# Experts held in SBUF with products by token, and half-precision pairs for the large products of a kernel's second half

### What is the reference?

```python
Q = jnp.einsum('btd,hkd->bthk', x, W_Q) + b_Q        # K and V likewise, 1024 features each
scores = jnp.einsum('bqhk,bshk->bhqs', Q, K) / jnp.sqrt(jnp.asarray(d_head, x.dtype))
out_h = jnp.einsum('bhqs,bshk->bqhk', jax.nn.softmax(scores, axis=-1), V)
x = x + jnp.einsum('bqhk,hdk->bqd', out_h, W_O) + b_O
...
top_vals, idx = jax.lax.top_k(scores, K)             # K = 2 of E = 8 experts, scores = softmax(xt @ gate_w.T)
xs = xt[:, None, :] * weights[:, :, None]
for e in range(E):
    mask = (idx == e).astype(x.dtype)
    h = jax.nn.silu(jnp.einsum('tkd,hd->tkh', xs, w1[e]) + b1[e])
    x2 = jnp.einsum('tkh,dh->tkd', h, w2[e]) + b2[e]
    x3 = jnp.einsum('tkd,hd->tkh', xs, w3[e]) + b3[e]
    y = y + jnp.sum(x2 * x3 * mask[:, :, None], axis=1)
z = jax.nn.silu(xt @ sw1.T) * (xt @ sw2.T) @ sw3.T    # shared expert, 512 features
```

### What was edited?

**Pairs in the second part.** The weights `w2` are loaded in six pieces into two staging areas and split in place: ScalarE writes the half-precision part (`hi_part`), VectorE the remainder (`lo_part`), both as steps of `joined`. The turned rows (`xt5`, `xt6`), the attention outputs (`o5`) and the shared expert's gate (`h`) are likewise split: ScalarE copies to half precision, then VectorE subtracts. The products with `w2` then go through `product` or `by_feature_pair`, three half-precision products in place of one float32 product. The value bias leaves the attention outputs; its product with the output projection is made once, by 24 products (`row_ps`), and added to that projection's bias row. The transposes of the probabilities move from the second half of a tile to its first.

**Resident experts.** All eight experts' weights are loaded once, seven by ScalarE's queue at the start of the second part and the last by SyncE's near its end, and their biases, repeated over the partitions, by one transfer. The expert tiles take them by an address read from `tile_at` on TensorE and VectorE (`value_load`). Only 128 rows are loaded for a tile. The products are by token (the rows are stationary, 256 weight columns move), still float32: two for `w1`, two for `w3`, two for `w2`. So the gate `h7` is what has to be transposed (with a copy, `ht7`), and the result needs no transposes. Biases are now added by VectorE. The next tile's rows are turned within the older half of the turn.

The orders of "between", "second" and "third" are new. The core of the diff:

```diff
+        def by_feature_pair(pe, dst, weight, act, chunks):
+
+            for i, oc in enumerate(chunks):
+                last = product(pe, dst[:, i * P:(i + 1) * P], [((weight[0][:, kc, oc * P:(oc + 1) * P], weight[1][:, kc, oc * P:(oc + 1) * P]),
+                                                                (act[0][:, kc], act[1][:, kc])) for kc in range(C)])
             return last
...
     "second": dict(
-        tensor=("oooyyyyyoyoyyoyyoo"),
+        tensor=("ooyyyoyoyyyyyoyoyo"),
...
     "third": dict(
-        tensor=("yoyo"),
-        scalar=("yooyyy"),
-        vector=("oooyy"),
+        tensor=("yooyo"),
+        scalar=("oyo"),
+        vector=("yyyoooo"),
...
-                    by_feature(pe, bank[:, 0:D], w2("aq", C, WIDE), xt_f, range(2 * g, 2 * g + 2))
-                    by_feature(pe, bank[:, D:2 * D], w2("ak", C, WIDE), xt_f, range(2 * g, 2 * g + 2)).then_inc(*did("qk5_ps"))
+                    by_feature_pair(pe, bank[:, 0:D], w2("aq", C, WIDE), xt_p, range(2 * g, 2 * g + 2))
+                    by_feature_pair(pe, bank[:, D:2 * D], w2("ak", C, WIDE), xt_p, range(2 * g, 2 * g + 2)).then_inc(*did("qk5_ps"))
...
-                need("o5_f", 2)
-                for k in range(8):
-                    last = pe.matmul(ps[:, 0, 0:D], o5_f[:, k], w2("ao", 8, D)[:, k, :], start=(k == 0), stop=(k == 7))
+                need("o5_lo", 2)
+                ao_hi, ao_lo = w2("ao", 8, D)
+                last = product(pe, ps[:, 0, 0:D], [((o5[:, 0, k], o5[:, 1, k]), (ao_hi[:, k], ao_lo[:, k])) for k in range(8)])
                 last.then_inc(*did("self5_y"))
...
+            def hi_part(act, i):
+
+                act.wait_ge(s[f"w_raw{i % W2_STAGES}"], 16 * (i // W2_STAGES) + 16)
+                act.activation(w2_pair(i)[:, 0], w2_stage(i), ACT.Copy).then_inc(s["w2_hi"], 1)
+                yield
...
+            def lo_part(dve, i):
+
+                dve.wait_ge(s["w2_hi"], i + 1)
+                dve.tensor_tensor(w2_pair(i)[:, 1], w2_stage(i), w2_pair(i)[:, 0], ALU.subtract).then_inc(s["w2_lo"], 1)
+                yield
...
+            def turned_lo(dve, t, n):
+
+                dve.wait_ge(*at(t, f"xt{n}_hi"))
+                dve.tensor_tensor(xt[:, 1].rearrange("p c n -> p (c n)"), ps[:, 0, 0:D], xt[:, 0].rearrange("p c n -> p (c n)"), ALU.subtract).then_inc(*did(f"xt{n}_lo"))
+                yield
...
+            def expert(engine, t):
+                return engine.value_load(tile_at[0:1, 0, bass.ds(total(t, LANES, lane), 1)], min_val=0, max_val=EXPERTS - 1)
...
+            def tensor1(pe, t):
+                at_w = expert(pe, t) * E_WORDS
                 pe.wait_ge(*at(t, "xt7"))
...
+                for bank, cols, name in ((1, 0, "u1_ps"), (3, D, "u3_ps")):
+                    for kc in range(C):
+                        last = pe.matmul(ps[:, bank, 0:D], xt7[:, kc], mem[:, bass.ds(at_w + (EXPERTS_AT + 2 * D * kc + cols), D)],
+                                         start=(kc == 0), stop=(kc == 1))
+                    last.then_inc(*did(name))
+                    yield
...
+            def vector2(dve, t):
+                at_b = expert(dve, t) * E_BIAS
+                dve.wait_ge(*at(t, "x2_ps"))
+                dve.tensor_tensor(x2, ps[:, 2, D:2 * D], mem[:, bass.ds(at_b + 2 * D, D)], ALU.add).then_inc(*did("x2"))
+                yield
+                dve.wait_ge(*at(t, "held7"))
                 dve.wait_ge(s[f"y_free{lane}"], total(t, 1, 1))
...
+            act.wait_ge(s["w2_lo"], len(W2_CHUNKS))
             act.wait_ge(s["first_over"], 1)
+            for e in range(EXPERTS - 1):
+                load_expert(act, e)
             skewed("second", "scalar", act, second, begun=True)
...
-            pe.wait_ge(s["w_rest_in"], 16)
+            pe.wait_ge(s["w2_lo"], len(W2_CHUNKS))
+            ao_hi, ao_lo = w2("ao", 8, D)
+            product(pe, psum[:, 3, 0:D], [((bv1_p[:, 0, k:k + 1].to_broadcast([P, P]), bv1_p[:, 1, k:k + 1].to_broadcast([P, P])),
+                                           (ao_hi[:, k], ao_lo[:, k])) for k in range(8)]).then_inc(s["row_ps"], 1)
+            pe.wait_ge(s["row_3"], 1)
```

More of the change, by code:

```diff
@@ L45 @@
         W_COLS[_half] += _n
+W2_CHUNKS = [("aq",), ("ak",), ("av",), ("ao",), ("gate", "sw1"), ("sw2", "sw3")]
+W2_STAGES = 2
+W2_STAGE = C * WIDE
 XKV_COLS = C * 2 * D
@@ L233, in carve, with build @@
     return a if dt == F32 else a.bitcast(dt)
-def build(nc, x_in, ctx_t, ctx_n, ctx_l, weights, ffn, experts, consts, biases, rows, mid, sorted_rows, pair_rows, out):
+def build(nc, x_in, ctx_t, ctx_n, ctx_l, weights, ffn, experts, expert_b, consts, biases, rows, mid, sorted_rows, pair_rows, out):
     ctx = ExitStack()
@@ L1216, in vector1 @@
                 yield from normalised(5, x0[:, :])
+                if joined:
+                    for i in range(2):
+                        yield from lo_part(dve, i)
+                yield from turned_lo(dve, t, 5)
                 for g in range(GROUPS):
@@ new lines, in expert_tiles, with load @@
+            arena = mem[:, E_LANE_AT + E_LANE * lane:E_LANE_AT + E_LANE * (lane + 1)]
+            rows = carve(arena, 0, ROW)
+            xt7, ht7 = [carve(arena, 258 + i * D, D).rearrange("p (c n) -> p c n", c=C) for i in range(2)]
+            v7, th7, h7, w7, x2, y7 = [carve(arena, 258 + (2 + i) * D, D) for i in range(6)]
+            pair_u, held = own[lane]["pair_u"], own[lane]["pair_f"]
+            def load(sp, trip):
+                row = sp.value_load(tile_at[0:1, 1, bass.ds(total(trip, LANES, lane), 1)], min_val=0, max_val=ROWS - P)
+                sp.dma_start(rows, sorted_rows[bass.ds(row, P), :]).then_inc(s[f"e_in{lane}"], 16)
@@ L1386, in tensor2 @@
                 pe.wait_ge(*at(t, "h7"))
-                for oc in range(C):
-                    for kc in range(C):
-                        last = pe.matmul(ps[:, 2, oc * P:(oc + 1) * P], w2[:, kc, oc * P:(oc + 1) * P], h7[:, kc], start=(kc == 0), stop=(kc == 1))
+                for c in range(C):
+                    last = pe.transpose(ps[:, 2, c * P:(c + 1) * P], h7[:, c * P:(c + 1) * P], ident)
+                last.then_inc(*did("ht_ps"))
+                yield
+                if not (isinstance(t[0], int) and t[0] == E_TRIPS - 1):
+                    turn_rows(pe, following(t))
@@ L1390, in tensor2 @@
+                yield
+                at_w = expert(pe, t) * E_WORDS
+                pe.wait_ge(*at(t, "w7"))
+                pe.sem_inc(s["pe_goes"], 1)
+                pe.wait_ge(*at(t, "ht7"))
+                for kc in range(C):
+                    last = pe.matmul(ps[:, 2, D:2 * D], ht7[:, kc], mem[:, bass.ds(at_w + (EXPERTS_AT + 4 * D + D * kc), D)],
+                                     start=(kc == 0), stop=(kc == 1))
                 last.then_inc(*did("x2_ps"))
                 yield
-                pe.wait_ge(*at(t, "prod", 2))
@@ L1691, in _ @@
             dve.sem_inc(s["planned"], 1)
+            dve.wait_ge(s["expert_b_in"], 16)
+            for lane in third:
+                lane["hold_pair"](dve, (0, 0))
             skewed("third", "vector", dve, third, E_TRIPS)
```

356 lines of the change are left out of this document (208 added, 148 removed).

### Where does the old version spend its time?

The page is one execution under the profiler, slowest core; times in us unless marked ns, Lnnn a source line. Parts: engine busy times, 40 slices in busy tenths (PEclk is TensorE's granted clock), DMA queues, the critical chain, the costliest instruction groups (busy, mean ns, idle before and its releaser), DMA issues.

```text
span 3619.3 us, 110153 instructions
## 1 busy us (share of the span) xinstructions
PE 2895.7 (80%) x44510; PEld 2308.2 (64%) x44510; DVE 1758.9 (49%) x4752; ACT 1050.4 (29%) x2234; POOL 496.3 (14%) x614
## 2 busy tenths in 40 slices
PE   3788887888878888888888878888888888857763
PEld 2566665666656666666666656777777777746662
DVE  4555555555554555555555553444444444423334
ACT  1333333333333333333333331111111111124431
POOL 2111111111111111111111111111111111112210
PEclk9799998998998999989899899989989999989996
DMA  4011111111111111011110120000000000037766
GB/s 161 28 42 34 36 47 30 46 35 36 47 31 47 34 36 47 29 48 35 36 47 29 48 80 13 15 12 14 14 16 14 13 14 13 11 127 224 227 203 213
DMA packets 104789, 201.66 MB, mean 56 GB/s; under 512 B 13288, under 2 KB 41456, under 8 KB 103408
## 3 DMA queue, kind: packets, MB, share of 16 engines
q1 hardware_dynamic: 93296, 173.85, 15.9%
q0 software_dynamic: 6528, 17.87, 1.3%
q10 hardware_dynamic: 4608, 4.20, 0.3%
HBM read 167.51 MB, written 28.35 MB: 54 GB/s over the span
## 4 chain that ended last, share of the span: by engine, by line
PE 73%; DVE 11%; issue 7%; ACT 5%; DMA 4%; SPq 0%; DVEq 0%; POOL 0%; POOLq 0%; ACTq 0%
PE ps L353 13%; PE ps L346 10%; PE ps L1125 5%; PE ps L673 4%; PE ps L690 4%; PE ps L359 4%; PE ps L1098 3%; PE ps L527 3%; PE ps L1380 3%; PE ps L669 2%; DMA y_pairs<-mem,pair_u 2%; PE ps L1118 2%; PE ps L693 2%; PE ps L1389 2%; PE ps L1145 2%
## 5 line engine op out<-in xcount | busy, mean ns | idle before, releaser
L353 PE MATMUL ps<-xt,mem 128*128 128x128 f32 x3840 | 473.6, 281 | 15.6 <-ACT xt L1152 14.7
L353 PEld LDWEIGHTS ps<-xt,mem 128*128 128x128 f32 x3840 | 449.6, 195 | 29.9 <-ACT xt L1152 22.1
L346 PE MATMUL ps<-mem 128*128 128x257 f16 (+1 forms) x3072 | 407.9, 293 | 1.7 <-ACT mem L801 1.7
L346 PEld LDWEIGHTS ps<-mem 128*128 128x128 f16 x3072 | 326.5, 106 | 69.4 <-issue 7.5
L746 ACT ACTIVATE mem<-ps 128x512 f32<-128x512 f32 (+3 forms) x320 | 177.2, 564 | 459.0 <-PE ps L700 166.9
L421 POOL TENSOR_TENSOR mem<-mem 128x514 f16<-128x514 f32 x136 | 160.9, 1185 | 746.4 <-ACT mem L416 746.4
L972 DVE RECIPROCAL mem<-ps 128x64 f32<-128x64 f32 x256 | 142.8, 558 | 179.7 <-PE ps L693 175.4
L988 POOL TENSOR_TENSOR rstd<-var_eps,neg_half 128x1 f32<-128x1 f32 x128 | 70.4, 550 | 1097.1 <-DVE var_eps L847 1097.1
L1125 PE MATMUL ps<-mem 128*128 128x256 f32 x512 | 181.6, 531 | 44.2 <-DVE mem L1242 44.2
L790 ACT ACTIVATE mem<-ps 128x512 f32<-128x512 f32 x256 | 152.3, 595 | 183.0 <-PE ps L673 183.0
L673 PE MATMUL ps<-mem 64*128 64x128 f32 x2048 | 192.2, 308 | 0.0
(11 more groups left out here) (245 smaller groups left out, 5407.2 us busy)
## 6 DMA issues: line engine op xcount, KB each, us to landing
mem<-in_experts SPq DMA_DIRECT2D x72, 512.0 KB, 3.7
mem<-in_ctx_t SPq DMA_DIRECT2D x136, 257.0 KB, 2.8
mem<-in_ctx_n SPq DMA_DIRECT2D x136, 256.0 KB, 3.5
mem<-in_experts SPq DMA_DIRECT2D x72, 259.0 KB
mem<-x_sorted SPq DMA_DIRECT2D x72, 128.5 KB
mem<-y_pairs SPq DMA_DIRECT2D x32, 256.0 KB, 3.9
x<-in_x_tok SPq DMA_DIRECT2D x34, 128.0 KB, 3.8
x_mid<-x SPq DMA_DIRECT2D x32, 128.0 KB, 1.7
```

The costliest lines, as they stand in the source:

```text
L346: last = pe.matmul(dst, a, b, start=i == 0 and j == 0, stop=i == n - 1 and j == 2)
L353: last = pe.matmul(dst[:, i * P:(i + 1) * P], weight[:, kc, oc * P:(oc + 1) * P], act[:, kc], start=(kc == 0), stop=(kc == 1))
```

### How long did it take before?

| | |
|---|---|
| median of 3 runs | 3620.68 us (3607.5 to 3620.88) |
| profiled execution, its own time | 3621.12 us |
| its span, first to last instruction | 3619.3 us |
| mean granted TensorE clock | 0.907 of full speed |
| PE busy | 2895.7 us (80%) |
| PEld busy | 2308.2 us (64%) |
| DVE busy | 1758.9 us (49%) |
| ACT busy | 1050.4 us (29%) |
| POOL busy | 496.3 us (14%) |

### What happened to the run time?

The kernel now needs 4.0% less time.

The changed kernel takes 3475.7 us (median of 4 runs, 3471.6 to 3477.9) against 3618.7 us before (median of 4): a ratio of 0.9603, 95% interval 0.9572 to 0.9635. The prediction was 3437 us in a range of 3370 to 3530. The profiled execution has a span of 3476.0 us, 143.3 less than before. So the direction and most of the mechanism held, and 39 us of the gain did not come.

What follows compares the result with a forecast made beforehand. TensorE's stream and few idle waits bound the second part, a chain of products, ScalarE and VectorE the third, not transfers. 3621.1 - 111 (turns) + 2 (last tile) + 8 (seam) - 83 (expert rounds) = 3437 us, range 3370 to 3530.

Steps and rivals of the forecast that it cites:

- Products: Second part: half-precision by-feature products, values, shared expert's last step and output projection, together minus 5.8 us a turn.
- The projection: Second part, output projection (L1125): low clock expected again, 4.9 us taken against 5.8 a turn, minus 0.9.
- Rival A: Second part: weight loads set the small products' pace, 0.08 us instead of 0.057; 3539 us in all; chance 0.12.
- the splits: Second part: VectorE's subtraction behind ScalarE's copy adds 0.6 us ahead of the projection, 0.5 behind layer norm 5's transposes.
- The other waits of the list: Second part: TensorE's waits for the last group's biases, the normalised probabilities and the gate's split or remainder.
- plus 1.5: Second part: less TensorE work to cover the softmax and router chains, 1.5 us more waiting a turn (bounds 0 and 3).
- plus 0.3: Second part: splits of layer norm 6 and the gate, behind the other lane's products, 0.3 us more a turn.
- Second part, waits: The prediction's list of TensorE's changed waits in the second part, plus 2.2 us a turn together.
- minus 0.7: Second part: probabilities' transposes moved ahead of the shared expert's last step hide ScalarE's exposed copy, 0.7 us less a turn.
- The seam: Between first and second part: w2's last subtractions, 24 bias products and an addition delay TensorE, plus 8 us (bounds 3 and 20).
- The third part: Expert rounds fall from 4.65 to 3.7 us, set by VectorE, GpSimd or TensorE; minus 83 us (bounds minus 104 and minus 40).
- Rival B: Third part: expert round stays at 4.65 us through slow landings or unhidden address reads; 3504 us in all; chance 0.09.

Runs made afterwards that it cites:

- experiment 6: Changed kernel with four half-precision products of 512 columns that nobody reads, put in TensorE's wait ahead of the output projection: 3467.8 us against 3475.7.
- experiment 3: Kernel before the change, with a hint ahead of the branch back of TensorE's second-part loop: 3598.4 us against 3617.8.
- experiment 2: Changed kernel with a hint ahead of the branch back of TensorE's second-part loop: 3428 us against 3475.7.
- e4: Changed kernel with two of the three products of each by-feature product in the second part left out: 3393.8 us against 3475.7.
- e8: Changed kernel with GpSimd waiting for lane 0's scatter only behind lane 1's, the sum of the outputs left out: 3471.4 us against 3475.7.
- e2: Changed kernel with VectorE's address reads for the third product's bias moved out of its way: 3471.2 us against 3475.7.
- e9: Changed kernel with both GpSimd's wait shortened and VectorE's address reads for the third product's bias moved: 3436.6 us against 3475.7.

### Why the prediction came out as it did

**Products: right.** Worked from the groups after, a turn's four kinds take 144 x 0.061 = 8.7 us (8.2 predicted), 2.75 (2.6), 1.48 in the timeline (1.3) and 4.2 (4.9): the sum fell by 5.7 us where 5.8 was predicted. The projection stayed at the lower clock, as expected, for its first 2.1 us; behind them the granted clock was 0.82 (experiment 6). Rival A falls: 61 ns over 2861 products is far from 80. The Trainium skill, TensorE: Matmul & The Clock Gate, section Back-to-back issue gap, which gives about 81 ns for this shape in a sustained stream, does not hold for this stream, in which each product has a weight load of its own (13529 loads beside 13530 products in the window above).

**Waits: the splits right, the others too high.** Ahead of the projection 2.01 us against 1.38, plus 0.63 (0.6 predicted); behind the transposes of layer norm 5, 0.93 against 0.47, plus 0.46 (0.5). The other waits of the list came out lower. Those for the biases (L1322, 12.0 us), for the normalised probabilities (L1149, 2.3) and, in the row of the projection, what is not VectorE's split (40.8 - 38.2 = 2.6, the gate's at most) come to 16.9 / 19.6 = 0.9 us a turn, where plus 1.5 and plus 0.3 had been taken.

**The step that failed** is in "Second part, waits". The list takes minus 0.7 because "the probabilities' transposes move ahead of the shared expert's last step, whose 1.3 us hide the copy", and puts nothing, without a reason, for the idle time "issue" that stood beside the copy's wait already (19.5 us in 19 turns). The copy's wait did go, from 16.6 us to none. But the sum priced it as if the small products could start once the copy was done, and every second turn their instructions were not there: "issue" rose from (19.5 + 5.3) / 19 = 1.3 us to 61.8 / 19.6 = 3.1 us a turn. The turn came to 900.0 / 31 = 29.0 us where 28.0 was predicted, 32 us in 31 turns. What the hint gives back grew from 22 us before the change (experiment 3) to 48 us after it (experiment 2), by 26 us or 0.84 us a turn, and that is most of the 32. With the hint in both kernels the turn falls from 956.6 / 31 = 30.9 to 852.2 / 31 = 27.5, by 3.4 us where 3.6 was predicted: without the stall the sum is nearly right. That is in part luck, since the waits that were put 0.9 us too high make up for the short holes in the small products, which the sum did not have: with the hint in both kernels they grew from 18.5 / 19.4 = 1.0 to 30.7 / 20.7 = 1.5 us a turn.

That the loop's longer code is what doubled the packets is only argued: each pass brought in 63 / 15 = 4.2 packets more than with the hint before and 126 / 15 = 8.4 after, and e4, with 96 products a turn fewer and no hint, has 280, as few as the hint leaves.

**The seam: near, by two terms.** Plus 8 was predicted from x_4 to the small products. The timeline after, to be held against the earlier trace rows:

```profile
2183.85 0.42 DVE L1024 TENSOR_TENSOR x<-ps,x 128x256 f32<-128x256 f32 x1 [1.22 <-PE ps L781]
...
2186.26 1.91 ACT L1204 ACTIVATE mem<-mem 128x2048 f16<-128x2048 f32 x1 [3.19 <-DMA mem<-in_weights]
...
2188.20 2.29 DVE L1216 TENSOR_TENSOR mem<-mem 128x2048 f16<-128x2048 f32 x1 [2.77 <-ACT mem L1204]
...
2190.55 5.30 PE L381 MATMUL ps<-mem,bv_p 128*128 128x256 f16 x24 [6.73 <-DVE mem L1216]
```

From that addition to the small products it is 2196.8 - 2183.85 = 12.9 us against 3.2: plus 9.7, with the last piece landing late (3.19 us of ScalarE) and the 24 products at the lower clock, both named as possible. The addition itself comes 4.2 us earlier than before, which the prediction did not have; which step of the first part gave that was not tried. That the start of the second part moved by only 5.5 us, near the 8, is so far luck.

**The third part: mechanism right in part, round 3.85 for 3.7.** I took 3.7 between VectorE's 3.6 and GpSimd's 3.4 to 4.2, and TensorE at 3.4. With GpSimd's wait shortened, VectorE's chain takes (3419.5 - 3144.9) / 71 = 3.87 us (e8); with one of VectorE's reads moved, GpSimd's takes (3418.8 - 3150.0) / 71 = 3.79 (e2); with both it is 3.38. So two terms were too small. For VectorE I took one of two reads as hidden, and neither was: the one that was moved was worth at least 3.87 - 3.38 = 0.5 us, and the other still stands in the chain of e9. GpSimd's I placed nearer its lower bound. TensorE's 3.4 was not reached as a limit; its busy time, 191 of 200 us or 3.2 us a round in e9, fits it. Nor are the three engines separate rows of work, as the prediction had them: in the changed kernel the chain that ended last goes through VectorE and its reads, TensorE's products and ScalarE in turn, with none of GpSimd's steps. Rival B, 4.65, falls with the loads gone.

### What carries over to other kernels?

When a profile puts idle time ahead of a long run of small instructions down to "issue" once a loop round, ask whether the branch brings the instructions in anew: compare the time and the instruction queue's packets with and without a hint, or the time alone with the loop written out (its packets hardly fell here, 394 against 409), and price it before making the loop longer. When removing one suspect changes next to nothing, look at what is waited for next in that very run, and shorten both together before giving up: here two chains of 3.8 us hid each other. Making one engine's work cheaper pays only down to the next chain: taking 180 us of products away gave 34 here. And an engine that is busy for 0.96 of a stretch need not be what sets its time; the chain that ended last tells.

### What did the hardware show that I had not expected?

A hint ahead of the branch back of TensorE's loop gave 48 / 15 = 3.2 us a pass in the changed kernel and 22 / 15 = 1.5 us in the one before, and left none of the long holes but one of 2.51 us in the last turn but one. The small products of 32 columns have short holes of 0.2 to 0.5 us, 1.5 us a turn with the hint, even where no branch is near. And the granted clock did not rise sooner when TensorE's dense work began 2 us sooner: in the turn shown it was at 0.50 for 3.8 us of that work, where without the filling it was at 0.50 for the projection's first 2.1 us and at 0.82 behind them; why is open.
